# Cross-attention over a work list: skipped columns in halves, projections in their own item's banks, work moved out of the space between two passes

**Trace summary.** The page is one execution under the profiler, slowest core; times in us unless marked ns, Lnnn a source line. Parts: engine busy times, 40 slices in busy tenths (PEclk is TensorE's granted clock), DMA queues, the critical chain, the costliest instruction groups (busy, mean ns, idle before and its releaser), DMA issues.

```text
span 777.6 us, 23202 instructions
## 1 busy us (share of the span) xinstructions
PE 578.6 (74%) x7465; PEld 422.6 (54%) x7466; DVE 446.1 (57%) x1377; ACT 249.6 (32%) x619; POOL 268.2 (34%) x320
## 2 busy tenths in 40 slices
PE   1588877888479999999775949939849824787870
PEld 1276666777123333333664937838838724676760
DVE  4656666888855551111679588487497452343334
ACT  1555552222134444444023234124124102232320
POOL 5134434456534444443001204304404331333330
PEclk9778999999699999999996969759759656999995
DMA  4198886567257762222000000000000025787865
GB/s 107 22 262 244 245 268 122 133 128 176 53 164 222 228 193 63 62 61 52 1 1 1 5 1 3 28 4 3 30 0 4 30 57 155 239 254 220 267 194 162
DMA packets 86866, 86.74 MB, mean 112 GB/s; under 512 B 11520, under 2 KB 66816, under 8 KB 86800
## 3 DMA queue, kind: packets, MB, share of 16 engines
q1 hardware_dynamic: 66816, 60.35, 30.0%
q10 hardware_dynamic: 17712, 20.81, 8.2%
q0 software_dynamic: 2272, 4.72, 1.7%
HBM read 69.94 MB, written 15.70 MB: 110 GB/s over the span
## 4 chain that ended last, share of the span: by engine, by line
PE 45%; DVE 21%; DMA 15%; SPq 7%; issue 7%; ACTq 1%; DVEq 1%; ACT 1%; POOL 1%; POOLq 0%
PE bank L643 8%; PE bank L751 7%; DMA w_s<-in_W 5%; PE bank L787 5%; DVE mx L1127 4%; PE bank L654 4%; PE bank L637 3%; PE bank L612 3%; PE bank L851 2%; DMA cw<-in_ctxT 2%; DMA kb<-kvd 2%; PE bank L729 2%; DMA hkA<-in_ctxT 1%; PE bank L862 1%; PE bank L599 1%
## 5 line engine op out<-in xcount | busy, mean ns | idle before, releaser
L509 POOL TENSOR_TENSOR q<-qT,head 128x512 f32<-128x512 f32 x138 | 147.1, 1067 | 195.0 <-PE bank L643 89.3
L955 ACT ACTIVATE pT<-bank 128x1024 f32<-128x1024 f32 x69 | 70.6, 1023 | 95.6 <-PE bank L643 95.6
L1127 DVE TENSOR_REDUCE mx<-bank 128x8 f32<-128x1024 f32 x69 | 84.2, 1220 | 17.5 <-PE bank L612 16.4
L612 PE MATMUL bank<-kv,q 64*128 64x128 f32 x1104 | 85.5, 298 | 0.3 <-DVE kv L1123 0.3
L1183 DVE TENSOR_TENSOR state<-state,bank 128x256 f32 x69 | 29.1, 421 | 97.1 <-PE bank L654 96.2
L643 PE MATMUL bank<-q,kb 64*128 64x512 f32 x276 | 80.8, 662 | 3.1 <-DMA kb<-kvd 1.9
L612 PEld LDWEIGHTS bank<-kv,q 64*128 64x128 f32 x1104 | 71.8, 199 | 9.3 <-issue 2.0
L558 POOL DMA_INDIRECT pairs<-ys,dest x39 | 37.3, 957 | 78.1 <-DVE ys L1451 77.8
L546 POOL TENSOR_TENSOR a1T<-eye,mdT 128x256 f32<-128x256 f32 x16 | 13.0, 811 | 148.1 <-DVE mdl L1340 148.1
L851 PE MATMUL bank<-xT,w_s 128*128 128x128 f32 x312 | 46.3, 294 | 20.1 <-DMA w_s<-in_W 19.9
L599 PE MATMUL bank<-cw,wk 128*128 128x128 f32 x138 | 35.7, 343 | 32.7 <-DMA cw<-in_ctxT 22.2
(11 more groups left out here) (313 smaller groups left out, 1102.8 us busy)
## 6 DMA issues: line engine op xcount, KB each, us to landing
hkB<-in_ctxT SPq DMA_DIRECT2D x32, 384.0 KB, 3.3
hkA<-in_ctxT SPq DMA_DIRECT2D x32, 352.5 KB, 5.0
w_s<-in_W SPq DMA_DIRECT2D x39, 256.0 KB, 3.6
w_s<-in_W ACTq DMA_DIRECT2D x39, 256.0 KB, 3.7
kvd<-kv ACTq DMA_DIRECT2D x69, 132.0 KB, 3.6
vb<-kvd SPq DMA_DIRECT2D x69, 68.0 KB, 1.9
cw<-in_ctxT SPq DMA_DIRECT2D x69, 64.0 KB, 3.0
mk<-in_mask SPq DMA_DIRECT2D x69, 64.0 KB, 3.6
```

Of the source, the lines that this page charges most:

```text
L509: return pool.tensor_tensor(q8[s][:], qT[:, bass.ds(b * S, S)].unsqueeze(1).to_broadcast([P, PAIRS, S]), head8[:].unsqueeze(2).to_broadcas ...
L612: mm = pe.matmul(EB[s][:, half, p * P:p * P + P], q8[s][r, 2 * p:2 * p + 2, :], kv[s][r, 0:KW], start=True, stop=True)
L955: act.activation(pT[s][:].rearrange("k p n -> k (p n)"), EB[s].rearrange("k h n -> k (h n)"), ACT.Exp).then_inc(s_exp, 1)
L1127: dve.tensor_reduce(mx[s][:], EB[s].rearrange("p h (j k) -> p (h j) k", k=KW), AX.X, ALU.max, negate=True).then_inc(s_nb, 1)
```

**Timings so far.**

| what | value |
|---|---|
| profiled execution | 779.31 us, span 777.6 us |
| mean granted TensorE clock | 0.869 of full |
| PE / VectorE / ScalarE / GpSimd busy | 578.6 / 446.1 / 249.6 / 268.2 us |
| pass A, first key projection starts | 34.75 us |
| pass A, last energies end | 195.07 us |
| pass B, first product starts | 205.76 us |
| hkA (skipped columns in pass A), issues, size, median time to landing | 32, 352.5 KB, 5.0 us |
| kvd store, issues, size, median time to landing | 69, 132.0 KB, 3.6 us |
| ScalarE sum over 705 columns | 0.79 us and 0.19 us to read the sum |

**Reference program.**

```python
q = layernorm(x) @ Wq.T;  k = context @ Wk.T;  v = context @ Wv.T      # 16 heads of 8
energy = einsum('bhqd,bhkd->bhqk', q, k)
energy = where(mask == 0, 1e-20, energy)        # at most 400 of a batch's 1601 keys are kept
attention = softmax(energy / sqrt(8), axis=3)
x = x + (einsum('bhqk,bhkd->bhqd', attention, v)) @ Wo.T + bo
x = x + memory_layer(layernorm(x));  x = x + experts(layernorm(x))
```

**Patch.**

- The 705 skipped columns of pass A are read and summed in two halves of at most 353: the first halves beside items 0 to 31, the second ones beside items 33 to 64, into `ws2`, which is added to `ws` after pass B. The first three halves are loaded at the program's start.
- The projections of item i are written to the two energy banks of item i's slot, which its energies overwrite later, instead of to banks 6 and 7. They wait for the maximum of item i-3 instead of for the masked keys of item i-1.
- VectorE takes the running minimum of item i-2 before the maximum of item i-1.
- Clearing `state` and two copies into `xs` go to GpSimd before the work list is ready; adding `bo` to `x_all` goes to GpSimd after the first three block products of pass B, which now wait for the last part of the split maxima.
- The four decay masks (`upD`, `up`, `loD`, `loO`) are computed by VectorE after pass A instead of before it.

```diff
+HALF = (ACTKEYS + 1) // 2
+HALFTRIPS = SUMTRIPS + 1
+LASTHALF = 2 * HALFTRIPS
+LEAST = LASTHALF + 1
-            hkA = [sb(f"hkA{s}", [P, ACTKEYS], stack=st1) for s in range(R)]
+            hkA = [sb(f"hkA{s}", [P, HALF], stack=st1) for s in range(R)]
...
@@ SyncE @@
+            for s in range(R):
+                sp.dma_start(hkA[s][:], ctxT[s, :, 0:HALF]).then_inc(s_hk[s], 16)
             sp.wait_ge(s_tab, 1)
...
                     if s < sums:
-                        sp.wait_ge(s_sumA, R * it + 1 + s)
-                        sp.dma_start(hkA[s][:], headA(R * it + R + s)).then_inc(s_hk[s], 16)
+                        if second:
+                            sp.wait_ge(s_sumA, R * it + s)
+                            sp.dma_start(hkA[s][:, 0:ACTKEYS - HALF], headA(R * it + R + s - R * HALFTRIPS, True)).then_inc(s_hk[s], 16)
+                        else:
+                            sp.wait_ge(s_sumA, R * it + 1 + s)
+                            sp.dma_start(hkA[s][:], headA(R * it + R + s, False)).then_inc(s_hk[s], 16)
...
-            with sp.Fori(SUMTRIPS, n - 1) as it:
+            sp.wait_ge(s_sumA, B)
+            fill_a(HALFTRIPS - 1, R, True)
+            with sp.Fori(HALFTRIPS, LASTHALF - 2) as it:
+                fill_a(it, R, True)
+            fill_a(LASTHALF - 2, B - R * SUMTRIPS, True)
+            with sp.Fori(LASTHALF - 1, n - 1) as it:
                 fill_a(it, 0)
@@ GpSimd @@
+            pool.memset(state[:], 0.0).then_inc(s_init, 1)
+            pool.tensor_copy(xs[:, :, D:D + 1].rearrange("p t c -> p (t c)"), pair2[:]).then_inc(s_rows, 1)
+            pool.tensor_copy(xs[:, :, D + 2:D + 4], pair2[:].unsqueeze(2).to_broadcast([P, TILES, 2])).then_inc(s_rows, 1)
             pool.wait_ge(s_tab, 1)
...
             firsts = words(pool, BATCH_, 0, B - 1)
+            pool.wait_ge(s_split, 3)
             for s in range(R):
                 pool.wait_ge(s_E, R * n)
                 blocks_of(firsts[s], s).then_inc(s_q8b, 1)
+            pool.wait_ge(s_wb, 176)
+            pool.tensor_tensor(x_all[:], x_all[:], bo_s[:].unsqueeze(1).to_broadcast([P, TILES, P]), ALU.add).then_inc(s_rows, 1)
@@ TensorE @@
-            def keys_values(i, s, arrived, first=False):
+            def keys_values(i, s, arrived, free=True):
                 pe.wait_ge(s_cw[s], arrived)
-                if not first:
-                    pe.wait_ge(s_kTm, i)
-                pe.matmul(KB[:, 0:KW], wk[:], cw[s][:], start=True, stop=True).then_inc(s_k, 1)
-                if not first:
-                    pe.wait_ge(s_vsb, 2 * i - 1)
-                pe.matmul(VB[:, 0:P], cw[s][:], wv[:], start=True, stop=True).then_inc(s_v, 1)
-            def energy(i, s, free=True):
+                if free:
+                    pe.wait_ge(s_nb, i - 2)
+                pe.matmul(EB[s][:, 0, 0:KW], wk[:], cw[s][:], start=True, stop=True).then_inc(s_k, 1)
+                pe.matmul(EB[s][:, 1, 0:P], cw[s][:], wv[:], start=True, stop=True).then_inc(s_v, 1)
+            def energy(i, s, values=None):
                 pe.wait_ge(s_q8, i + 1)
                 pe.wait_ge(s_kTm, i + 1)
-                if free:
-                    pe.wait_ge(s_nb, i - 2)
+                pe.wait_ge(s_vsb, 2 * i + 1 if values is None else values)
@@ ScalarE @@
                     if s < sums:
-                        act.wait_ge(s_hk[s], 16 * it + 16)
+                        k = i - R * HALFTRIPS if second else i
+                        before = len(range(s, B, R)) - HALFTRIPS if second else 0
+                        width = ACTKEYS - HALF if second else HALF
+                        total = ws2[:, bass.ds(k, 1)] if second else ws[:, bass.ds(k, 1), 0:1].rearrange("p a c -> p (a c)")
+                        act.wait_ge(s_hk[s], 16 * it + 16 + 16 * before)
                         if not (first and s == 0):
-                            act.wait_ge(s_sumA, i)
-                        act.activation(hkjunk[:], hkA[s][:], ACT.Copy, accum_out=ws[:, bass.ds(i, 1), 0:1].rearrange("p a c -> p (a c)"))\
-                           .then_inc(s_sumA, 1)
+                            act.wait_ge(s_sumA, i - 1 if second else i)
+                        act.activation(hkjunk[:, 0:width], hkA[s][:, 0:width], ACT.Copy, accum_out=total).then_inc(s_sumA, 1)
@@ VectorE @@
-            dve.wait_ge(s_dcy, 3 + 2 * MH)
-            for q_, (m, pw_) in enumerate(((upD, powU), (up, powU), (loD, powL), (loO, powL))):
-                v.step(dve.tensor_tensor(m[:], shape2[:, q_, :].unsqueeze(1).to_broadcast([P, MH, S]), pw_[:], ALU.mult))
...
-                        keys(R * it + s, s, 16 * it + 16, first)
-                        largest(R * it + s - 1, (s + 2) % R)
-                        if bs is None:
-                            bs = words(dve, SLOT_, 0, B)[0:2] if first else words(dve, SLOT_, R * it - 1, B)
-                        kept_least(R * it + s - 1, (s + 2) % R, bs[s - R], Chain(dve, d_ch, n0 + R * it + s - 1))
+                        keys(i, s, 16 * it + (16 * turn + 16), not turn)
+                        if s == (0 if turn else 1):
+                            bs = words(dve, SLOT_, R * it + (R - 2), B) if turn else words(dve, SLOT_, 0, B)
+                        if turn or s > 1:
+                            kept_least(R * it + (R * turn + s - 2), (s + 1) % R, bs[s if turn else 0],
+                                       Chain(dve, d_ch, n0 + R * it + (R * turn + s - 2)))
+                        largest(R * it + (R * turn + s - 1), (s + 2) % R)
...
-            v.step(dve.memset(state[:], 0.0))
-            dve.wait_ge(s_wb, 176)
-            v.step(dve.tensor_tensor(x_all[:], x_all[:], bo_s[:].unsqueeze(1).to_broadcast([P, TILES, P]), ALU.add))
-            v.link(dve.tensor_copy(xs[:, :, D:D + 1].rearrange("p t c -> p (t c)"), pair2[:]))
-            v.step(dve.tensor_copy(xs[:, :, D + 2:D + 4], pair2[:].unsqueeze(2).to_broadcast([P, TILES, 2])))
...
+            dve.wait_ge(s_dcy, 3 + 2 * MH)
+            for q_, (m, pw_) in enumerate(((upD, powU), (up, powU), (loD, powL), (loO, powL))):
+                v.step(dve.tensor_tensor(m[:], shape2[:, q_, :].unsqueeze(1).to_broadcast([P, MH, S]), pw_[:], ALU.mult))
...
+            v.link(dve.tensor_tensor(ws[:, :, 0], ws[:, :, 0], ws2[:], ALU.add))
```

More of the change, by code:

```diff
@@ L170, in build @@
             mk = [sb(f"mk{s}", [P, KW], I32, stack=st1) for s in range(R)]
-            hkA = [sb(f"hkA{s}", [P, ACTKEYS], stack=st1) for s in range(R)]
-            hkjunk = sb("hkjunk", [P, ACTKEYS], stack=st1)
+            hkA = [sb(f"hkA{s}", [P, HALF], stack=st1) for s in range(R)]
+            hkjunk = sb("hkjunk", [P, HALF], stack=st1)
             hkB = [sb(f"hkB{s}", [P, CHUNKS, KW], stack=st1) for s in range(R)]
@@ L185, in build @@
             wsum = sb("wsum", [P, B], stack=st1)
+            ws2 = sb("ws2", [P, B], stack=st1)
             rd, wr_ = ([sb(f"{n}{s}", [P, 4, PAIRS], stack=st1) for s in range(2)] for n in ("rd", "wr_"))
@@ L232, in build @@
         s_tab = sem("table_ready")
+        s_rows = sem("rows_prepared")
         s_ends = sem("ends_blanked")
@@ L309, in build @@
         PVB = bank[6]
-        KB, VB = bank[6], bank[7]
+        KB = bank[6]
         def turned_row(eng, t, half):
@@ L324, in _ @@
                 sp.dma_start(la_s[MD * h:MD * h + MD, :], log_alpha[h:h + 1].partition_broadcast(MD)).then_inc(s_dec, 16)
+            for s in range(R):
+                sp.dma_start(hkA[s][:], ctxT[s, :, 0:HALF]).then_inc(s_hk[s], 16)
             sp.wait_ge(s_tab, 1)
-            n = sp.value_load(npairs[0:1, 0:1], min_val=SUMTRIPS + 2, max_val=B * WINDOWS // R + 1)
+            n = sp.value_load(npairs[0:1, 0:1], min_val=LEAST, max_val=B * WINDOWS // R + 1)
             def windows(t):
@@ L333, in windows, with headA @@
                         for b, k0 in zip(words(sp, BATCH_, R * t, B - 1), words(sp, START_, R * t, SK - KW))]
-            def headA(i):
-                return ctxT[bass.ds(i, 1), :, 0:ACTKEYS].rearrange("a p n -> p (a n)")
+            def headA(i, second):
+                lo, hi = (HALF, ACTKEYS) if second else (0, HALF)
+                return ctxT[bass.ds(i, 1), :, lo:hi].rearrange("a p n -> p (a n)")
             def headB(i):
@@ L342, in _, with fill_a @@
                 sp.dma_start(mk[s][:], held_keys).then_inc(s_mk[s], 16)
-            for s in range(R):
-                sp.dma_start(hkA[s][:], headA(s)).then_inc(s_hk[s], 16)
-            def fill_a(it, sums):
+            def fill_a(it, sums, second=False):
                 for s, (cols, held_keys) in enumerate(windows(it + 1)):
@@ L373, in _ @@
                 sp.dma_start(vb[s][:, 0:KVC - KW], kvd[s, :, KW:KVC]).then_inc(s_vb[s], 16)
-            sp.wait_ge(s_init, R + 2)
+            sp.wait_ge(s_init, R + 3)
             for t in range(3):
@@ L501, in _ @@
                 pool.memset(vb[s][:, KVC - KW:VPAD], 0.0).then_inc(s_init, 1)
+            pool.memset(state[:], 0.0).then_inc(s_init, 1)
```

(93 more changed lines are left out.)

**After the run.** Slower: a run takes 1.1% more time than it did.

The changed kernel takes 788.64 us, the median of four runs (784.54 to 795.87), beside 777.17 us (775.21 to 780.63) for the kernel before: a ratio of 1.011, with a 95% interval of 1.006 to 1.016. It is slower by about 11.5 us, where a gain of 24 was forecast. The profiled executions have spans of 777.6 and 794.1 us, the second from the slowest of the four changed runs; read by stage they give

The account below looks back on a forecast made before the run. It took pass A to be bound by full DMA engines in its first part and by PE's work and waits later. From 779 us, 18 for pass A with the decay masks and 6 for the gap gave 755, between 744 and 766.

Parts of the forecast that it names:

- the first part of pass A: Pass A, first 33 items: 2.6 us each, because skipped columns of 352 KB per item fill the DMA engines (0.85 busy).
- relief from spreading: Pass A: halves over 64 items need about 0.4 us of all engines more per item, 0.9 busy at 1.95 us.
- 2.02 us per item: Pass A: nearly all items at this pace, 69 x 2.02 + 5 = 144 us instead of 162, a gain of 17.
- the decay masks leaving the start: Start of the kernel: about 1 us gained on top of pass A's 17.
- the emptied gap: Before pass B: clearing off VectorE ends PE's 3.5 us wait and a clock fall; with faster splitting, 5 to 6 us.
- the separate banks: Pass A, second part: with the later minimum, they remove PE's waits of 0.2 and 0.4 us per trip for masked keys.
- The strongest way to the other side: Pass A: shorter rows keep DMA full through item 63, 2.6 us per item, kernel 795 us; slower by over 1%: 0.02.

**Why the prediction was wrong.**

**The main cause.** Halving the skipped columns adds 32 transfers to pass A, and pass A's pace is set by the stream of instructions on SyncE that issues them. Each issue takes 0.57 us of it and each trip of three items about 2 us more for register loads and the branch, so trips with nine issues took 7.0 us or more, whatever they moved, but for those at the ends of a loop, without its branch (6.6 to 6.9). Before, nine trips had nine issues and one had eight; now nineteen have nine and two have eight. The trips behind the first part went from 5.98 to 7.16 us, which is 13 us over eleven trips; the first part gave back 3 us over nine (7.61 to 7.28), and pass A became 9.6 us longer. Two runs tell this from the bytes: with the same issues and only 16 columns in each, the kernel stayed at 789.00 us against 788.64; with all the columns but the window masks loaded only for the first three items, six issues per trip, it took 762.94 us. The spacing of the issues was 0.57 us at a DMA share of 0.85 and at 0.53 alike, so it was not full queues that spaced them. With the halves alone undone the kernel took 776.80 us. Beside pass A, a longer start cost 5.6 us and the space between the passes with pass B gave back 3.3.

**Where the forecast of 755 us went wrong, step by step.**

- It took the first part of pass A (2.6 us per item) to be limited by the DMA engines, which were 0.85 busy, and expected relief from spreading. This step failed. SyncE issued at 0.57 us apiece there too, with trips of 7.0 us where nothing else held it up, so of the 7.61 us of a trip only about 0.6 could be won. Spreading the bytes took the share from 0.85 to 0.70 and the first part's trips only to 7.28 us; taking nearly all the columns' bytes away left them at 7.22. The forecast counted DMA time, store latency and engine work, and left the issuing engine out.
- It expected 2.02 us per item for nearly all 69 items. The changed kernel has 2.4; the whole of pass A took 169.9 us instead of 144. That is the mis-forecast in one number: 26 us of the 34 between 755 and 789. The sum had a slip as well: it set 162 us for pass A before, which lasted 160.3, and called the 18 us between 162 and 144 a gain of 17.
- It expected about 1 us from the decay masks leaving the start. The start became 5.6 us longer instead, because clearing `state` on GpSimd (7.13 us) held a 0.17 us instruction of VectorE for 6.14 us, and the layer norm, the item list and everything else hang on that. Moving the clearing to GpSimd had been counted at nothing. With it as VectorE's first instruction, while VectorE waits for x, the first key projection stood at 35.03 us instead of 40.34. That is still no earlier than the 34.75 of before, so the 1 us of the masks never showed.
- It expected 5 to 6 us from the emptied gap. The mechanism was right: PE's 3.52 us wait for `state` and the second fall of the clock went away, and pass B became 4.0 us shorter. The splitting of the maxima also ran faster (a subtraction of 0.43 us instead of 1.15), but the split rows' transfers took longer to land (a median of 5.9 us instead of 4.5 for SyncE's), the gap itself grew by 0.7, and PE waited 1.66 us for one window's keys. The term measures 3.3 us, and 2.2 to 5.8 in six variants of the changed kernel.
- It expected the separate banks to take off waits of 0.2 and 0.4 us per trip. They did: PE no longer waits for the masked keys. But with whole columns, where SyncE has six issues per trip, the second part's trips stayed at 6.02 us, against 5.98 before. There VectorE's running minimum, moved to where GpSimd's block products run, took a median of 0.38 us instead of 0.17, and PE waited for the maxima. With whole columns and the clearing first, putting the minimum back right behind its maximum made the kernel slower (784.94 us against 772.96); VectorE then idled 0.70 us per trip at a register load ahead of a maximum, but no run isolates that load, and how much the stretched minimum alone costs stays open. With all the halves' bytes and six issues per trip, a trip took 5.8 us on average, near PE's own 5.6.

The strongest way to the other side was named as DMA engines full through item 63 at 2.6 us per item, for 795 us. The items did stay slow, at 2.4, and 788.64 lies near that number, but by luck: the DMA engines were 0.71 busy, and the reason was the other one.

**What the trace of before would have told.** The timeline of the kernel before, SyncE, one trip (`L348` window, `L350` mask, `L353` skipped columns):

```profile
93.50 0.33 SPq L348 DMA_DIRECT2D cw<-in_ctxT  x1
94.07 0.33 SPq L350 DMA_DIRECT2D mk<-in_mask  x1
94.61 0.33 SPq L353 DMA_DIRECT2D hkA<-in_ctxT  x1
...
98.02 0.33 SPq L353 DMA_DIRECT2D hkA<-in_ctxT  x1
100.53 0.33 SPq L348 DMA_DIRECT2D cw<-in_ctxT  x1
```

SyncE issued the trip's nine transfers 0.57 us apart and the next trip began 7.03 us after this one, with no wait of SyncE on anything in between. Nine times 0.57 plus 1.9 leaves no room for a shorter trip, and 32 more issues at 0.57 us are 18 us of that stream. Of these 13 showed, as trips with six issues had been held to 5.98 us by other waits.

On GpSimd's hold over VectorE the Trainium skill, "SBUF — State Buffer", section "SBUF: two separate sides", says that the two engines share one pair of ports under an "exclusive lock", where the one that comes second blocks for the other's whole instruction; on VectorE's side this concerns instructions in a 2-port mode, and those with two inputs in SBUF against a GpSimd instruction that reads SBUF. The traces here agree: the decay mask has two inputs in SBUF, and its 0.41 us became 4.72 beside a 4.68 us addition. The other instruction has one input, and its 0.17 us became 6.14 beside a 7.13 us memset; in which mode it ran no run shows. The maxima, which read PSUM, kept their 1.21 us beside GpSimd's products, and the masked keys, which read PSUM and one tile in SBUF, kept their 0.28.

**What to carry to other kernels.**

Before splitting a transfer, count the instruction stream of the engine that issues it: issues per trip times the spacing that the trace shows, plus its register loads and branch; if that sum is the trip's length, fewer issues help and fewer bytes don't. A high DMA share beside it proves nothing until a run with the same issues and hardly any bytes has been seen. Work moved to GpSimd is not free because GpSimd is idle: look at which instructions of VectorE run beside it. Here a 0.17 us instruction with its input in SBUF and three instructions with both inputs there were held, while maxima and masked keys read from PSUM were not. The long memset cost least on VectorE itself, while it was idle anyway.

**What was not expected of the hardware.**

- One issue with computed addresses costs SyncE 0.57 us of stream, of which the record shows 0.33; a load of three table words into registers takes 0.66 to 1.12 us.
- The hold is not mutual in every case: VectorE's 7.10 us memset at the program's start left GpSimd's work beside it at its old lengths (0.1 to 0.5 us apiece), while GpSimd's memset of the same tile held one of VectorE's for 6.14 us.
- A running minimum of 8 elements per partition, 0.17 us alone, took up to 1.02 us beside GpSimd's block product of 1.04.
